# Mask rows through DRAM in a shorter form, weight preparation at another place, and a new order of jobs and steps, in a three-layer attention kernel

## The edit

1. The 24 mask rows (128 values each) are written to DRAM once, in reversed order, where before each was written 64 times over. The read takes, for each query, 64 values that begin one further on, so that the reads overlap; GpSimd reverses the keys when it builds the mask.
2. ScalarE issues the read of the mask rows before its small operations on gamma.
3. The weight preparation moves from the start of round 0 to the last step of round -1, ahead of the first scores.
4. GpSimd zeroes the key tile of layer 2 after the mask of layer 0.
5. The jobs get other parts of the round, and the order within a step changes on TensorE, ScalarE and VectorE.

```diff
...
-    0: [('acc', 0, -1, 0)],
-    1: [('acc', 0, -1, 1)],
-    2: [('attT', 1, -1, 0)],
-    3: [('acc', 0, -1, 2)],
-    4: [('value', 0, 0, 0)],
-    6: [('ff2', 0, -1, 0)],
-    7: [('var', 0, -1, 2), ('key', 1, 0, 0)],
-    10: [('proj', 1, -1, 0), ('value', 1, 0, 0), ('var', 1, -1, 1), ('attT', 2, -2, 0)],
-    12: [('proj', 2, -2, 0)],
+    0: [('attT', 1, -1, 0), ('key', 1, 0, 0)],
+    1: [('acc', 0, -1, 0)],
+    2: [('value', 0, 0, 0)],
+    3: [('acc', 0, -1, 1)],
+    5: [('acc', 0, -1, 2), ('ff2', 0, -1, 0)],
+    7: [('var', 0, -1, 2)],
+    9: [('proj', 1, -1, 0)],
+    10: [('var', 1, -1, 1), ('attT', 2, -2, 0)],
+    11: [('proj', 2, -2, 0)],
-    15: [('value', 2, -1, 0), ('key', 2, -1, 0)],
-    16: [('ff1', 2, -2, 0), ('ff1', 2, -2, 1)],
-    17: [('ff1', 2, -2, 2), ('acc', 2, -2, 0), ('acc', 2, -2, 1)],
-    21: [('ff1', 2, -2, 3)],
-    22: [('acc', 2, -2, 2)],
-    23: [('ff2', 2, -2, 0)],
-    25: [('var', 2, -2, 2), ('key', 0, 1, 0)],
-    27: [('attT', 0, 0, 0)],
-    28: [('proj', 0, 0, 0)],
-    29: [('var', 0, 0, 1)],
-    32: [('ff1', 0, 0, 0), ('ff1', 0, 0, 1), ('ff1', 0, 0, 2), ('ff1', 0, 0, 3)],
+    14: [('key', 2, -1, 0)],
+    15: [('ff1', 2, -2, 0)],
+    17: [('value', 1, 0, 0), ('ff1', 2, -2, 1)],
+    18: [('ff1', 2, -2, 2)],
+    19: [('acc', 2, -2, 0), ('ff1', 2, -2, 3)],
+    22: [('value', 2, -1, 0), ('acc', 2, -2, 1), ('acc', 2, -2, 2)],
+    24: [('ff2', 2, -2, 0)],
+    25: [('attT', 0, 0, 0), ('var', 2, -2, 2)],
+    27: [('proj', 0, 0, 0)],
+    28: [('var', 0, 0, 1)],
+    29: [('key', 0, 1, 0)],
+    31: [('ff1', 0, 0, 0)],
+    32: [('ff1', 0, 0, 1)],
+    33: [('ff1', 0, 0, 2), ('ff1', 0, 0, 3)],
...
-        if i == 0 and rest:
-            rest()
+            if rest and (i, r) == (FIRST_ROUND, STEPS - 1):
+                rest()
...
-        skew = nc.dram_tensor("skew", [L * H, S * (SKEW + 1)], F32, kind="Internal").ap()
+        skew = nc.dram_tensor("skew", [L * H, SKEW], F32, kind="Internal").ap()
...
 
             def step(i, r):
                 jobs(i, PARTS * r)
+                stage(i, r, 3, logitsT)
                 stage(i, r, 1, causal)
-                stage(i, r, 3, logitsT)
                 jobs(i, PARTS * r + 1)
+                jobs(i, PARTS * r + 2)
                 stage(i, r, -1, scores)
                 stage(i, r, 3, weighted)
-                jobs(i, PARTS * r + 2)
 
             rounds(pe, step, prepare_weights)
 
...
-            nc.scalar.dma_start(bass.AP(skew.tensor, 0, [[S * (SKEW + 1), L * H], [SKEW + 1, S], [1, SKEW]]),
-                                hidden[:].unsqueeze(1).to_broadcast([L * H, S, SKEW])).then_inc(skew_written, 16)
+            nc.scalar.dma_start(skew[:], hidden[:]).then_inc(skew_written, 16)
+            act.wait_ge(skew_written, 16)
+            for n in range(BT):
+                nc.scalar.dma_start(shifted_mask[n * S:(n + 1) * S].rearrange("p l h k -> p (l h) k"),
+                                    bass.AP(skew.tensor, 0, [[1, S], [SKEW, L * H], [1, S]])).then_inc(skew_read, 16)
-            act.wait_ge(skew_written, 16)
-            for n in range(BT):
-                nc.scalar.dma_start(shifted_mask[n * S:(n + 1) * S].rearrange("p l h k -> p (l h) k"),
-                                    bass.AP(skew.tensor, S, [[SKEW, S], [S * (SKEW + 1), L * H], [1, S]])).then_inc(skew_read, 16)
             def prepare_weights():
...
                         inverse_deviation(i, layer, c, which)
 
             def step(i, r):
+                norms(i, PARTS * r + 1)
+                jobs(i, PARTS * r)
                 stage(i, r, 2, roots)
                 stage(i, r, 2, decays)
                 jobs(i, PARTS * r + 1)
-                jobs(i, PARTS * r)
+                norms(i, PARTS * r)
+                stage(i, r, 3, probs)
                 stage(i, r, 0, exp1)
-                stage(i, r, 3, probs)
                 jobs(i, PARTS * r + 2)
-                norms(i, PARTS * r)
+                norms(i, PARTS * r + 2)
                 stage(i, r, 1, logs)
-                norms(i, PARTS * r + 1)
-                norms(i, PARTS * r + 2)
 
             rounds(act, step, prepare_weights)
 
...
-            setup(nc.vector.memset(hidden[:, 0:S], 0.0))
+            setup(nc.vector.memset(hidden[:, S:SKEW], 0.0))
             dve.wait_ge(setup_act, 1)
-            setup(nc.vector.tensor_tensor(hidden[:, S:SKEW], al[:, :, 0], al[:, :, 1], ALU.is_ge))
+            setup(nc.vector.tensor_tensor(hidden[:, 0:S][:, ::-1], al[:, :, 0], al[:, :, 1], ALU.is_ge))
...
 
             def step(i, r):
                 stage(i, r, 1, scan)
+                norms(i, PARTS * r + 2, 2, scale)
+                norms(i, PARTS * r + 1, 2, scale)
+                norms(i, PARTS * r, 2, scale)
                 stage(i, r, 1, den1_of)
-                norms(i, PARTS * r + 1, 2, affine)
+                norms(i, PARTS * r + 2, 2, affine)
+                norms(i, PARTS * r, 2, affine)
                 stage(i, r, 0, max1)
                 stage(i, r, 4, rden2_of)
+                stage(i, r, 1, rden1_of)
                 stage(i, r, 0, shift1)
-                stage(i, r, 1, rden1_of)
-                norms(i, PARTS * r + 2, 2, scale)
-                norms(i, PARTS * r, 2, scale)
+                norms(i, PARTS * r + 1, 2, affine)
                 stage(i, r, 2, logits)
                 stage(i, r, 4, attend)
-                norms(i, PARTS * r + 2, 2, affine)
-                norms(i, PARTS * r, 2, affine)
-                norms(i, PARTS * r + 1, 2, scale)
                 stage(i, r, 2, max2)
 
             rounds(dve, step)
...
-            nc.gpsimd.memset(kx[2][:].rearrange("p h t -> p (h t)"), 0.0).then_inc(last_zeroed, 1)
             for l in range(L):
-                    nc.gpsimd.affine_select(out=per_head(mask_bias[rows, l]), in_=shifted_mask[rows, l], compare_op=ALU.is_ge,
+                    nc.gpsimd.affine_select(out=per_head(mask_bias[rows, l]), in_=shifted_mask[rows, l][:, :, ::-1], compare_op=ALU.is_ge,
+                if l == 0:
+                    nc.gpsimd.memset(kx[2][:].rearrange("p h t -> p (h t)"), 0.0).then_inc(last_zeroed, 1)

```

## The program it belongs to

```python
def attention(q, k, v, src_mask, dam, zero_pad, gammas):
    scores = jnp.einsum('bhqd,bhkd->bhqk', q, k) / math.sqrt(dk)
    sc = jax.nn.softmax(jnp.where(damb, scores, NEG), axis=-1)
    sc = sc * smb * damb
    distcum = jnp.cumsum(sc, axis=-1)
    disttot = jnp.sum(sc, axis=-1, keepdims=True)
    dist = jnp.sqrt(jnp.clip((disttot - distcum) * pos, 0.0, None))
    te = jnp.clip(jnp.exp(dist * -jax.nn.softplus(gammas)), 1e-05, 100000.0)
    scores = jnp.where(damb, jnp.where(smb, scores * te, NEG), NEG)
    scores = jax.nn.softmax(scores, axis=-1)
    return jnp.einsum('bhqk,bhkd->bhqd', scores, v)
...
x = layernorm(query + concat @ oW.T + ob)          # each layer
x = layernorm(x + relu(x @ w1.T + b1) @ w2.T + b2) # layers 0 and 2
```

## The kernel as it stood

| what | value |
|---|---|
| time, median of 3 runs | 1175.03 us (1173.71 to 1176.72) |
| profiled execution: its own time, its span | 1172.95 us, 1171.2 us |
| TensorE matmul busy (PE) | 1041.8 us, 89% |
| VectorE busy (DVE) | 977.0 us, 83% |
| ScalarE busy (ACT) | 938.0 us, 80% |
| GpSimd busy (POOL) | 789.6 us, 67% |
| mean granted TensorE clock | 0.979 of full speed |

### Profiler output for the unedited kernel

One profiled execution on the slowest core, in us unless ns is written; L12 is line 12 of the kernel. 1 busy time (PEld: TensorE's weight loads), 2 busy tenths in 40 slices (PEclk: granted clock), 3 DMA queues, 4 the chain that ended last, 5 costly groups with the idle time before them and its releaser, 6 DMA issues.

```text
span 1171.2 us, 21694 instructions
## 1 busy us (share of the span) xinstructions
PE 1041.8 (89%) x6558; PEld 536.1 (46%) x6654; DVE 977.0 (83%) x1848; ACT 938.0 (80%) x1654; POOL 789.6 (67%) x610
## 2 busy tenths in 40 slices
PE   1778899999999999999999999999999999999866
PEld 0443444454444444444544445444544545454422
DVE  5667989989898998989898998989899898989270
ACT  2567888888988888888988888898888888898542
POOL 5465777767676776767777776767777676867150
PEclk9889999999999999999999999999999999999977
DMA  6101110010101100110111001010110011000000
GB/s 156 28 18 36 29 36 16 31 36 27 43 29 36 36 18 27 36 36 27 37 35 36 16 31 34 27 45 27 36 36 23 23 36 37 28 23 15 9 11 9
DMA packets 29717, 37.26 MB, mean 32 GB/s; under 512 B 11076, under 2 KB 13044, under 8 KB 29684
## 3 DMA queue, kind: packets, MB, share of 16 engines
q1 hardware_dynamic: 25032, 35.28, 10.7%
q10 hardware_dynamic: 4652, 1.57, 0.7%
HBM read 19.26 MB, written 4.98 MB: 21 GB/s over the span
## 4 chain that ended last, share of the span: by engine, by line
PE 55%; DVE 16%; ACT 12%; issue 12%; DMA 2%; SPq 1%; POOL 1%; ACTq 0%; DVEq 0%; POOLq 0%
PE psS L461 10%; PE psJ L535 10%; PE psJ L544 6%; PE psJ L532 5%; PE psO L487 4%; ACT vx L665 3%; DVE neg L774 3%; DVE W L789 3%; PE psJ L506 3%; PE psT L411 3%; ACT square L682 3%; PE psJ L514 3%; PE psJ L524 3%; PE psJ L529 3%; PE psS L458 2%
## 5 line engine op out<-in xcount | busy, mean ns | idle before, releaser
L959 POOL TENSOR_TENSOR W<-W,neg 128x512 f32<-128x512 f32 x192 | 334.8, 1744 | 144.3 <-DVE neg L810 144.3
L948 POOL TENSOR_TENSOR W<-W,decay 128x512 f32<-128x512 f32 x192 | 243.5, 1268 | 84.1 <-DVE W L789 84.1
L955 POOL TENSOR_TENSOR W<-W,rden 128x512 f32<-128x512 f32 x192 | 200.1, 1042 | 111.6 <-DVE rden L799 102.8
L789 DVE TENSOR_TENSOR_SCAN W<-E,keep 128x512 f32<-128x512 f32 x192 | 255.3, 1330 | 15.4 <-ACT E L621 14.2
L461 PE MATMUL psS<-kx,kh 128*64 128x512 f32 x768 | 212.2, 631 | 5.9 <-DMA kx<-kh 2.5
L774 DVE TENSOR_REDUCE neg<-psS 128x8 f32<-128x512 f32 x192 | 131.4, 684 | 86.6 <-PE psS L461 86.4
L487 PEld LDWEIGHTS psO<-vx,PT 128*64 128x64 f32 x3072 | 124.2, 141 | 121.2 <-issue 115.1
L621 ACT ACTIVATE E<-E 128x512 f32<-128x512 f32 x192 | 119.5, 623 | 52.2 <-DVE E L781 50.7
L626 ACT ACTIVATE W<-W,small 128x512 f32<-128x512 f32 x192 | 137.9, 718 | 5.7 <-POOL W L955 5.3
L643 ACT ACTIVATE PT<-psT 128x512 f32<-128x512 f32 x192 | 112.3, 585 | 33.0 <-PE psT L411 32.7
L806 DVE SCALAR_TENSOR_TENSOR W<-W,psS 128x512 f32<-128x512 f32 x192 | 125.6, 654 | 9.0 <-ACT W L637 9.0
(11 more groups left out here) (106 smaller groups left out, 1339.0 us busy)
## 6 DMA issues: line engine op xcount, KB each, us to landing
kx<-kh SPq DMA_DIRECT2D x384, 32.0 KB, 1.9
xT<-in_ctx SPq DMA_DIRECT2D x16, 256.0 KB, 2.6
xT<-in_x SPq DMA_DIRECT2D x16, 256.0 KB, 2.8
xres<-in_ctx SPq DMA_DIRECT2D x16, 256.0 KB, 2.7
xres<-in_x SPq DMA_DIRECT2D x16, 256.0 KB, 2.7
out<-outT SPq DMA_DIRECT2D x16, 256.0 KB, 2.1
skew<-hidden ACTq DMA_DIRECT2D x1, 768.0 KB
hT<-skew ACTq DMA_DIRECT2D x2, 384.0 KB, 5.5
```

What stands on the lines that cost most here:

```text
L789: nc.vector.tensor_tensor_scan(W[t][:, ::-1], E[t][:, 1:H * S + 1][:, ::-1], keep[:, BMASK[layer]][:, ::-1], 0.0, ALU.add, ALU.mult).then_ ...
L948: nc.gpsimd.tensor_tensor(W[t][:], W[t][:], decay[:, layer], ALU.mult).then_inc(decay_done, 1)
L955: nc.gpsimd.tensor_tensor(per_head(W[t][:]), per_head(W[t][:]), over_keys(rden1[:, t]), ALU.mult).then_inc(dist_done, 1)
L959: nc.gpsimd.tensor_tensor(per_head(W[t][:]), per_head(W[t][:]), over_keys(neg2[:, t]), ALU.add).then_inc(shift2_done, 1)
```

## Measured

New time over old: 0.9549, so faster.

The changed kernel takes 1121.13 us (1118.85 to 1125.28) against 1174.37 us (the median of four runs; the 1175.03 above is that of the first three): a ratio of 0.9549, 95% interval 0.9514 to 0.9584, 53 us faster. Of one profiled execution the span fell from 1171.2 to 1117.1 us, 54.1 us.

The account below looks back on a forecast made before the run. TensorE was taken to set the loop's pace (matmuls 449.88 of 480 us), VectorE close behind at 433.78. Setup 13 us and loop 11 us sum to 24 us off: 1151 us, range 1126 to 1170.

Parts of the forecast that it names:

- The setup, forecast at 13 us: Before the loop: earlier key eviction and hidden weight preparation bring the second tile's scores from 36.74 to about 23.5 us, saving some 13.
- The first is the time of the write: Setup, mask rows: written data shrink by a factor of 64, so ScalarE evicts the first keys at about 10 us, not 18.58.
- The second step is the weight preparation: Setup, TensorE: its 8.5 us up to the second tile now run beside the filling of the keys; first scores could start at 18.
- The loop, forecast at 11 us: Loop: TensorE's jobs ahead of the scores and norm scaling moved shorten the circle of scores and logits, saving 11 us.
- a quarter of TensorE's wait for logits: Loop, TensorE: scores wait for a bank until the logits are done, 44.7 us; a quarter, 11 us, taken as gain.
- priced only as a danger: Loop: VectorE's 58.8 us wait for scores could grow by half, 29 us, eating the setup's gain.
- The forecast's own bound: Loop, TensorE: step order can win back only part of the 30 us left beside the matmuls in each 480 us.
- The mechanism, all jobs ahead of the scores and the scaling out of the way: Loop: TensorE's jobs precede the scores, norm scaling leaves the stretch from first maximum to logits; the circle shortens, 11 us.
- The strongest way to slower: Loop: transposes wait each step for GpSimd's shift, late scores hold VectorE; 29 us more waiting, 1191 us; chance of slower 0.10.
- The last round, which the forecast left as it was: End of the kernel: the forecast left the last round as it is and counted no gain there.

## Looking back

### Why the prediction was wrong in size

**The main cause of the outcome.** Some 43 of the 53 us come from the loop, whose round fell from 66.72 to 63.81 us; the kernel with the new setup alone took 1163.75 us against 1173.52, at rounds as long as before. The loop's gain belongs, as far as was tried, to the new places of the jobs and the new step orders together: with the old places, TensorE's old order or VectorE's old order put back, the changed kernel took 1257.60, 1268.76 and 1183.36 us. The new places with all the old orders were not tried; of their moves, the values later, alone or with one of two more, made the kernel before slower (1192.98 to 1208.36 us). What got shorter is the time that the engines stand, not their work. In twelve rounds VectorE was busy for 721 us before and 716 after, and idle for 79.8 and 49.3; TensorE's matmul side was idle for 44.0 and 14.7. VectorE's wait for scores fell from 50.6 to 3.5 us, though some of it only moved to other results (16.7 us before, 41.6 after). Before, TensorE worked through several jobs in line ahead of the scores and stood there for what ScalarE had not delivered (13.6 us for squares and 7.7 for evictions on the matmul side); the jobs now lie elsewhere, and both of these waits are gone there.

For one group of jobs the price is measured. With projection, values and variance of layer 1 and the transposes of layer 2 in one place again, the changed kernel took 1146.92 us, 25.8 more; TensorE's wait for the value evictions was back at 17.6 us, and VectorE stood 46.8 us ahead of layer 1's normalised tile (x1T) instead of 18.8, but only 13.5 for scores. So the place of this group is worth 26 of the 43 us within the new orders, and by the waits it acts more through a late scaling of x1T than through late scores. The other 17 us are not divided among single jobs, and the share of the places against that of the orders can't be given, since each half put back alone loses more than the whole brings.

**The setup, forecast at 13 us: right in kind, too large, and its nearness partly luck.** The run with the setup alone gained 10 us, of which its profile shows 6.2 at the start and 3.3 at the end of the kernel, at another granted clock (below). The forecast had the key eviction at about 10 us and the second tile's scores at 23.5; they came at 13.03 and 29.86. Two steps failed. The first is the time of the write, now a 64th of the data: the forecast left under 6 us from its issue to the eviction, but ScalarE went on only 5.2 us after the issue (4.70 to 9.90 us) and then still issued the two reads (2.35 us) and did its operations on gamma, so that 8.3 us passed. In these first 20 us the weights and inputs load as well (DMA share 0.78). The Trainium skill's page "DMA: Bandwidth & Descriptors", section "Anatomy of one DMA", says of the GpSimd path that a transfer has a fixed cost of about 2 us that does not shrink with its size. The transfer here is one of 12 KB on ScalarE's queue, and no run divides its 5.2 us into a fixed cost and the load beside it, so the trace neither bears the figure out nor speaks against it. The second step is the weight preparation, which was taken to hide behind the filling of the keys. It took 10.3 us on TensorE, until about 24 us, and the first scores waited for it: 12.2 us from eviction to first scores where the forecast had 7.7, so that they came at 25.21 us against 26.29 before. The 5.5 us that the forecast leaves from the first scores to the second tile's are not worked out in it (its own rows give 10.4 less 8.5, that is 2); 4.65 were measured.

**The loop, forecast at 11 us: the mis-sized term, 43 us.** The forecast took a quarter of TensorE's wait for logits (44.7 us in 960) as what could be won, and gave no reason for the quarter. That wait did shrink by about as much, from 35.2 to 22.0 us in twelve rounds, but most of the gain lay elsewhere. The larger row beside it, VectorE's wait for scores (58.8 us), was priced only as a danger, and it was this one that went, nearly whole. The forecast's own bound would have allowed the gain: it said that only a part of the 30 us without matmuls could be won in each 480 us, and of those 480 us 21 went (4.4%), while it counted on 11 us in all. The matmul busy time of twelve rounds hardly moved (757.0 and 750.9 us). The Trainium skill's page "Perfetto Trace Analysis", section "Identifying the Most-Contended Engine", says that matmul busy share is not a good measure for how close TensorE is to its limit and gives the weight loads' share as a better one. The traces do not decide this: matmuls filled 757.0 of 801 us or 95% before and 98% after, weight loads 49% and 52% (391.06 of 801 and 394.83 of 765.6 us), and the 35.4 us that went are fewer than the 44.0 that the matmul share left.

In the eleven kernels the work of VectorE in twelve rounds is nearly constant (706 to 730 us), while its idle time goes from 49.3 us (changed) over 79.8 (before) to about 157 (old places in the new orders). The same holds for TensorE's matmuls (750 to 780 us busy, 14.7 to 109 idle), so this doesn't show which of the two sets the pace. Nor can a single wait be taken for the time that its removal would bring: with the values later and the keys earlier in the kernel before, VectorE's wait for scores fell from 50.6 to 29.5 us, and the kernel was 18 us slower.

**The mechanism, all jobs ahead of the scores and the scaling out of the way: wrong as a cause by itself.** TensorE's new order alone, with the new setup, took 1255.15 us where the same kernel without it takes 1163.75; VectorE's wait for scores rose to 121.8 us in twelve rounds. Within the new places and the other new orders the same order is worth 147 us (1268.76 us without it). So its sign depends on the rest: the forecast treated the pieces as terms of a sum, and they are not. The step orders let the jobs be early, and the places have the inputs ready where the orders now stand. ScalarE evicts jobs first in its step, which is right only if TensorE did them before the scores; VectorE scales first, which is right only if the variance was done earlier and layer 2's projection had read the tile (x1T) that the scaling overwrites. With the old places VectorE stood there for 4.56 us in each round.

**The strongest way to slower** was the transposes ahead of the causal matmul and late scores, 1191 us. It did not happen in the whole change, where the transposes' wait for GpSimd was 4.4 us in twelve rounds. The late scores did come with TensorE's order alone, and harder (1255.15 us); the transposes' wait for GpSimd was only 3.2 us there, so that half of it did not come at all.

**The last round, which the forecast left as it was**, is 3.3 us shorter behind the last tile (39.0 against 42.3 us). The kernel with the setup alone and the old places and orders has the same 39.0, so this needs no new order: TensorE's granted clock there was 0.66 before and 0.76 in both others. Nor does the new setup bring it: in the five other kernels with the new setup, which have some of the old places or orders, the end took 39.1 us at 0.76 once and 41.0 to 43.7 us at 0.66 or 0.67 four times. So of the 10 us that the kernel with the new setup gained some 6 are saved at the start, and some 3 come from the clock at the end, whose cause is open.

### What to carry to other kernels

When several engines of a software pipeline are nearly filled, price a reordering by the waits at one place of the round at a time, and look which other waits end just behind the one that goes. In the kernel before, moving the values alone took 17.6 us of waiting away in twelve rounds, and the kernel got 33 us slower: the waits for a square and for the key transfers lay right behind it, and the moved values held up other work. A wait that goes can also come back ahead of the next result, so compare an engine's whole idle time and not one row. Orders of several engines and the places of the jobs are one setting: a part of it, tried alone, can be worse by several times what the whole brings, so neither a bad half speaks against the whole nor a good whole for its halves. Where work moves ahead of a first use, check that it isn't itself what the use then waits for.

### What the hardware showed besides

The mask read got slower, not faster, when its rows came overlapping from 12 KB instead of from 64 copies: 7.1 to 8.7 us from issue to landing for its two halves, where they took 4.7 to 6.3. It also ran earlier, beside the weight loads, and no run divides the two. GpSimd began the masks at 19.43 us instead of 24.01, ahead of the first scores, so it cost nothing here.

The end of the kernel came at different granted clocks of TensorE. Behind the last tile's first maximum, with the same instructions, first in the kernel before and then in the one with the setup alone:

```profile
1128.90:1171.20 42.30, 26.90 (x112) 13.62 (x111) 10.87 (x23) 14.59 (x24) 8.51 (x8) 0.66 0.02 7
```

```profile
1122.70:1161.70 39.00, 22.92 (x112) 12.11 (x111) 10.88 (x23) 14.59 (x24) 8.52 (x8) 0.76 0.02 7
```

The mean granted clock was 0.66 and 0.76 of full speed (2.4 GHz; the lower level, 1.2 GHz, is 0.5), and a group of six feed-forward matmuls took 5.46 us in the first and 2.81 in the second. That is most of the 3.3 us at the end. In all eleven traces the end took 39.0 to 39.1 us at 0.76 (three kernels) and 41.0 to 43.7 us at 0.62 to 0.70 (eight). What set the clock there was not tried, and these are single executions.
